# Decoder kernel on one core: first feed-forward part reordered, constant matmuls in TensorE's waits, and another order of the sums in the recurrent stage

### What does this kernel compute?

```python
def act_qdq(x):                       # one scale for the whole tensor
    scale = max(max(|x|) / 32767, 1e-12)
    return clip(round(x / scale), -32768, 32767) * scale
x = act_qdq(layernorm(x))
up = act_qdq(x @ w_up.T);  gate = act_qdq(x @ w_gate.T)      # 384 channels each
sig = clip(round(sigmoid(gate) * 65536), 0, 65535) / 65536
gate = act_qdq(gate * sig);  o = act_qdq(gate * up);  return o @ w_down.T
...
for i in range(4):                    # recurrent stage, 256 channels
    xn = rmsnorm(h, g1[i]);  hid, gate = split(xn @ Whg[i] + bhg[i])
    h = scan(sigmoid(-gate), sigmoid(gate) * g(hid)) @ Wo[i] + bo[i] + h
    h = rmsnorm(h, g2[i]) + h
```

### Which lines change?

In the first feed-forward part the gate is made and quantized first, from three banks of PSUM without a copy; ScalarE copies the up half and does its two rounding passes. The clipping passes of the quantizations go, and the maximum of a column is spread by one matmul whose weights are that column broadcast. The sigmoid's factor of 1/65536 moves into the next scale, and the last quantization and the down matmul go by thirds. `stream(n, at)` issues n matmuls of `ones` by `ident` with 384 columns into a bank that nothing reads afterwards; there are some 80 in all, most of them ahead of waits of TensorE. In the recurrent stage stream 1's sum, addition and norm after the recurrence stand ahead of stream 0's following norm. One projection more precedes the first turn of the row maxima in the second attention. Core of the diff (the other `stream` calls are left out):

```diff
@@ -54,9 +54,9 @@
...
 ATTN0_DVE = {"a_copied": 0, "y0_ready": 2, "ypad_ready": 3, "kv_var": 4, "vcols_ready": 5, "bqs_ready": 6, "qmask_ready": 7, "kv_normal": 8, "vm_ready": 9, "kvm_ready": 10, "f1_abs": 11, "att_ready": 12}
 ATTN0_ACT = {"kv_log": 0, "kv_rstd": 1, "q0_ready": 2, "gelu_ready": 3}
-FFN0_DVE = {"fx_ready": 0, "gate_quant": 1, "fo_ready": 2}
-FFN0_PE = {"ug_made": 0, "fd_made": 2}
-FFN0_ACT = {"gate_copied": 0, "gate_sig": 1}
+FFN0_DVE = {"fx_ready": 0, "gate_read": 1, "gate_quant": 2, "up_sized": 5, "fo_ready": 6}
+FFN0_PE = {"gate_made": 0, "up_made": 3, "fd_made": 4}
+FFN0_ACT = {"up_copied": 0, "gate_sig": 1, "up_quant": 2}
 TAIL_ACT = {"t_log": 0, "t_rstd": 1, "xq_copied": 2}
 TAIL_DVE = {"t_var": 0, "gu_scale": 1, "xq_quant": 2}
...
@@ -638,6 +643,11 @@
                 k = src.shape[0]
                 return pe.transpose(dst, src, idn[0:k, 0:k])
 
+            def stream(n, at):
+
+                for _ in range(n):
+                    mm(bank(at, 384), ones[:, :], ident[:, :].unsqueeze(1).to_broadcast([128, 3, 128]), start=True, stop=True)
+
 
             pe.wait_ge(on("x_loaded"), 16)
             for t in range(TT):
...
@@ -779,6 +789,8 @@
                 a_turn(0, r, 4 + r)
             for r in range(3):
                 a_kproj(0, r, 4 + r)
+            pe.wait_ge(on("attn0_dve"), ATTN0_DVE["vcols_ready"] + 1)
+            stream(6, 0)
             pe.wait_ge(on("attn0_dve"), ATTN0_DVE["kv_normal"] + 1)
             pe.wait_ge(on("k_copied"), 3)
...
@@ -959,7 +972,7 @@
 
             def attend1(src):
                 pe.wait_ge(on("k_ones"), 3)
-                ahead = [0, 2, 3, 5, 6, 8, 9]
+                ahead = [0, 2, 3, 5, 6, 8, 10]
                 for r in range(NR):
                     first_rows(r)
                     for h in range(ahead[r - 1] if r else 0, ahead[r]):
@@ -973,6 +986,9 @@
                     for kt in range(KT):
                         early, late = row_steps(b)
                         scores(b, kt)
+                        if b == 0 and kt < 2:
+                            pe.wait_ge(on("qt_copied1"), 1 + H)
+                            stream(2 - kt, 6)
                         if kt in early and b + 1 < B:
                             row_step(b + 1, early[kt][1])
                         if kt == FLIP and b + 1 < B:
...
@@ -1034,12 +1059,7 @@
             def peak(n):
 
                 pe.wait_ge(on("peak_col"), n + 1)
-                flip(bank(2, 128)[0:1, :], st[:, 0:1]).then_inc(on("peak_turned"), 1)
-                pe.wait_ge(on("peak_one"), n + 1)
-                mm(bank(2, 1, 256), ones[0:1, :], st[0:1, 1:2], start=True, stop=True).then_inc(on("peak_made"), 1)
-
-
-
+                mm(bank(2, 128), peak_of(n).to_broadcast([128, 128]), ident[:, :], start=True, stop=True).then_inc(on("peak_made"), 1)
 
             def x1_turn(weight, first, what, width, rhs):
                 for n in range(8):
...
@@ -1057,19 +1078,25 @@
             pe.wait_ge(on("f0_copied"), 3)
             pe.wait_ge(on("x1_copied"), 1)
             pe.wait_ge(on("x1_copied"), 2)
+            stream(2, 6)
             pe.wait_ge(on("ffn0_dve"), FFN0_DVE["fx_ready"] + 1)
-            for n in range(2):
-                for t in range(3):
-                    last = mm(bank((5, 6, 7, 3, 4, 0)[3 * n + t], N), f0T[:, n, 128 * t:128 * t + 128], Y[:, :], start=True, stop=True)
-                last.then_inc(on("ffn0_pe"), 1)
+            for t in range(3):
+                mm(bank(5 + t, N), f0T[:, 1, 128 * t:128 * t + 128], Y[:, :], start=True, stop=True).then_inc(on("ffn0_pe"), 1)
+            for t in range(3):
+                last = mm(bank((3, 4, 0)[t], N), f0T[:, 0, 128 * t:128 * t + 128], Y[:, :], start=True, stop=True)
+            last.then_inc(on("ffn0_pe"), 1)
             peak(1)
+            stream(2, 1)
+            pe.wait_ge(on("ffn0_dve"), FFN0_DVE["gate_read"] + 1)
             x1_turn(v1_w, 5, "x1_turned", CA, gained)
             peak(2)
+            pe.wait_ge(on("ffn0_act"), FFN0_ACT["up_copied"] + 1)
             for h in range(H):
                 rows = slice(64 * (h % 2), 64 * (h % 2) + 64)
                 at = ((3, 4), (0, 7))[h // 8][h % 2]
                 last = mm(bank(at, CA, 128 * (h // 2 % 4)), q1T[rows, h // 2, :], k1T[rows, h // 2, :], start=True, stop=True)
             last.then_inc(on("kg1_made"), 1)
+            stream(5, 1)
             peak(3)
             pe.wait_ge(on("x1_copied"), 3)
             pe.wait_ge(on("kg1_copied"), 1)
...
@@ -1077,14 +1104,17 @@
                 rows = slice(64 * (h % 2), 64 * (h % 2) + 64)
                 last = mm(bank(4 + 2 * (h % 2) + h // 8, 128, 128 * (h // 2 % 4))[0:CA, :], v1T[rows, h // 2, :], o1_w[rows, h // 2, :], start=True, stop=True)
             last.then_inc(on("vo_made"), 1)
+            stream(1, 1)
             peak(4)
-            pe.wait_ge(on("ffn0_dve"), FFN0_DVE["fo_ready"] + 1)
+            stream(2, 1)
             for t in range(3):
+                pe.wait_ge(on("ffn0_dve"), FFN0_DVE["fo_ready"] + t + 1)
                 last = mm(bank(3, N), f0T[:, 2, 128 * t:128 * t + 128], PM[:, t, :], start=(t == 0), stop=(t == 2))
             last.then_inc(on("ffn0_pe"), 1)
 
 
             norm(3, X[:, :])
+            stream(2, 2)
             pe.wait_ge(on("r_loaded"), 16 * 10)
             pe.wait_ge(on("y_ready"), 2)
             for m in range(2):
...
@@ -1116,13 +1146,14 @@
                     last.then_inc(on("gru_made%d" % s), 1)
 
             tiles = list(enumerate((3, 0, 4, 1, 5, 2)))
+            stream(1, 1)
             sums(0, 0)
             sums(1, 0)
+            stream(1, 2)
             for i in range(L):
-                gates(0, i, tiles[0:2])
                 if i:
                     sums(1, 2 * i)
-                gates(0, i, tiles[2:6])
+                gates(0, i, tiles)
                 gates(1, i, tiles)
                 for k in range(3):
                     gru(0, i, k)
@@ -1130,8 +1161,11 @@
                     gru(1, i, k)
                 sums(0, 2 * i + 1)
                 gru(1, i, 2)
+                stream(1, 2)
+                sums(1, 2 * i + 1)
                 sums(0, 2 * i + 2)
-                sums(1, 2 * i + 1)
+                stream(1, 2)
+            stream(3, 2)
             sums(1, 2 * L)
             for s in range(2):
                 pe.wait_ge(on("hn_ready%d" % s), L + 1)
...
@@ -1446,20 +1484,26 @@
             fn(q1T[:, :, :].rearrange("p t c -> p (t c)"), ps[:, 6 * 512:8 * 512], ACT.Copy).then_inc(on("x1_copied"), 1)
             act.wait_ge(on("x1_turned"), 2)
             fn(k1T[:, :, :], ps[:, 4 * 512:6 * 512].rearrange("p (t c) -> p t c", c=128)[:, :, 0:CA], ACT.Copy, scale=D1 ** -0.5).then_inc(on("x1_copied"), 1)
-            act.wait_ge(on("ffn0_pe"), FFN0_PE["ug_made"] + 2)
+            act.wait_ge(on("ffn0_pe"), FFN0_PE["up_made"] + 1)
             for t, k in enumerate((3, 4, 0)):
-                last = fn(PN[:, t, :], bank(k, N), ACT.Copy)
+                last = fn(PM[:, t, :], bank(k, N), ACT.Copy)
             last.then_inc(on("ffn0_act"), 1)
             act.wait_ge(on("x1_turned"), 3)
             fn(v1T[:, :, :], ps[:, 5 * 512:7 * 512].rearrange("p (t c) -> p t c", c=128)[:, :, 0:CA], ACT.Copy).then_inc(on("x1_copied"), 1)
-            act.wait_ge(on("ffn0_dve"), FFN0_DVE["gate_quant"] + 1)
-            fn(PO[:, :, :], PN[:, :, :], ACT.Sigmoid).then_inc(on("ffn0_act"), 1)
+            for t in range(3):
+                act.wait_ge(on("ffn0_dve"), FFN0_DVE["gate_quant"] + t + 1)
+                last = fn(PO[:, t, :], PN[:, t, :], ACT.Sigmoid)
+            last.then_inc(on("ffn0_act"), 1)
             act.wait_ge(on("kg1_made"), 1)
             for h in range(4):
                 at = (3, 4, 0, 7)[h]
                 last = fn(KG[:, 8 * (h // 2):8 * (h // 2) + 8, :].rearrange("p (j i) c -> p i j c", i=2)[:, h % 2],
                           bank(at).rearrange("p (j c) -> p j c", c=128)[:, :, 0:CA], ACT.Copy)
             last.then_inc(on("kg1_copied"), 1)
+            act.wait_ge(on("ffn0_dve"), FFN0_DVE["up_sized"] + 1)
+            fn(PM[:, :, :], PM[:, :, :], ACT.Identity, scale=peak_of(2, 2), bias=gs[:, 4:5]).then_inc(on("up_rounded"), 1)
+            act.wait_ge(on("up_rounded"), 1)
+            fn(PM[:, :, :], PM[:, :, :], ACT.Identity, bias=gs[:, 5:6]).then_inc(on("ffn0_act"), 1)
             act.wait_ge(on("vo_made"), 2)
             fn(VO[1][:, :, :].rearrange("p (j i) c -> p i j c", i=2), ps[0:CA, 4 * 512:8 * 512].rearrange("p (i j c) -> p i j c", i=2, c=128), ACT.Copy).then_inc(on("vo_copied"), 1)
             act.preload_act_table_set(EXP_LN_SET)
...
@@ -1507,10 +1551,10 @@
                     root(0)
                 squares(0, 2 * i + 1)
                 inverse(0, 2 * i + 1)
+                squares(1, 2 * i + 1)
                 squares(0, 2 * i + 2)
-                squares(1, 2 * i + 1)
+                inverse(1, 2 * i + 1)
                 inverse(0, 2 * i + 2)
```

(105 more changed lines are left out.)

### Where does the old version spend its time?

How to read it: one execution, slowest core, us unless ns; L and a number is a source line. 1 busy time by engine, 2 the same in 40 slices (tenths; PEclk the granted TensorE clock), 3 DMA queues, 4 the chain that set the end, 5 groups by cost and what they waited for, 6 DMA issues and landing times.

```text
span 922.4 us, 10241 instructions
## 1 busy us (share of the span) xinstructions
PE 792.5 (86%) x3568; PEld 569.5 (62%) x3568; DVE 617.5 (67%) x891; ACT 537.7 (58%) x1004; POOL 246.4 (27%) x150
## 2 busy tenths in 40 slices
PE   5566999999999998747777778999999999999952
PEld 2344666566565655434666654788888888888731
DVE  2845889899899963473676756757777677561137
ACT  1333666666665550223677734978979879677311
POOL 4241000000000010000000010667667677678400
PEclk9666999999999999756899868999999999999965
DMA  5515546445435113310000000001001010000000
GB/s 131 132 45 123 114 104 139 107 93 136 112 78 120 41 32 110 130 28 23 1 0 1 1 25 2 27 2 46 21 27 46 2 47 21 2 21 22 1 0 10
DMA packets 48201, 48.95 MB, mean 53 GB/s; under 512 B 32110, under 2 KB 41782, under 8 KB 48149
## 3 DMA queue, kind: packets, MB, share of 16 engines
q1 hardware_dynamic: 42885, 45.71, 20.1%
q10 hardware_dynamic: 5265, 2.60, 1.1%
HBM read 28.67 MB, written 0.50 MB: 32 GB/s over the span
## 4 chain that ended last, share of the span: by engine, by line
PE 68%; DVE 16%; ACT 9%; DMA 3%; issue 2%; POOL 1%; ACTq 0%; POOLq 0%; DVEq 0%
PE ps L900 12%; PE ps L747 12%; PE ps L837 5%; PE ps L711 4%; PE ps L884 4%; PE ps L885 4%; PE ps L886 4%; PE ps L639 4%; PE ps L733 3%; PE ps L922 3%; DMA scratch<-SH 3%; PE ps L1098 2%; DVE MX L1700 2%; PE ps L1106 2%; PE ps L811 1%
## 5 line engine op out<-in xcount | busy, mean ns | idle before, releaser
L629 POOL TENSOR_TENSOR PL<-P,PH 125x896 fp32r<-125x896 f32 x96 | 208.9, 2176 | 117.0 <-ACT PH L1382 116.8
L747 PE MATMUL ps<-prob_room,CX 125*97 125x448 f32 (+1 forms) x384 | 175.8, 540 | 0.0
L1256 ACT ACTIVATE prob_room<-ps,col_top 125x448 f32<-125x448 f32 x192 | 119.7, 632 | 47.8 <-PE ps L733 47.5
L1742 DVE SCALAR_TENSOR_TENSOR prob_room<-prob_room 125x448 f32<-125x448 f32 x192 | 112.2, 618 | 22.5 <-ACT prob_room L1256 16.0
L1673 DVE TENSOR_REDUCE MXC<-ps 128x2 f32<-128x1000 f32 (+1 forms) x77 | 88.3, 1147 | 53.1 <-PE ps L837 53.1
L1379 ACT ACTIVATE P<-ps,col_top 125x896 f32<-125x896 f32 x96 | 96.9, 1009 | 42.0 <-PE ps L886 41.3
L1700 DVE TENSOR_REDUCE MX<-ps 112x1 f32<-112x1500 f32 x64 | 109.3, 1712 | 15.7 <-PE ps L711 14.8
L733 PE MATMUL ps<-QS,KS 98*125 98x224 f32 x384 | 116.8, 387 | 1.2 <-DMA QS<-scratch 1.2
L733 PEld LDWEIGHTS ps<-QS,KS 98*125 98x125 f32 x384 | 71.1, 191 | 58.1 <-issue 47.5
L1382 ACT ACTIVATE PH<-ps,col_top 125x896 fp32r<-125x896 f32 x96 | 96.0, 1000 | 0.0
L711 PE MATMUL ps<-KS,QS 96*112 96x500 f32 x192 | 71.5, 483 | 6.0 <-DVE MX L1700 6.0
(11 more groups left out here) (372 smaller groups left out, 1452.5 us busy)
## 6 DMA issues: line engine op xcount, KB each, us to landing
KS<-KH SPq DMA_DIRECT2D x64, 187.5 KB, 3.8
RB<-scratch SPq DMA_DIRECT2D x14, 448.0 KB, 4.0
KS<-KL SPq DMA_DIRECT2D x32, 187.5 KB, 3.9
raw<-in_ctx_dram SPq DMA_DIRECT2D x8, 562.5 KB
CX<-in_ctx_dram SPq DMA_DIRECT2D x7, 562.5 KB
prob_room<-scratch SPq DMA_DIRECT2D x16, 224.0 KB, 3.1
wide_room<-in_L_attn_Whg_dram SPq DMA_DIRECT2D x4, 768.0 KB, 7.6
prob_room<-in_L_attn_Wo_dram SPq DMA_DIRECT2D x4, 384.0 KB, 8.2
```

Source lines behind the costliest of these rows:

```text
L629: pool.tensor_tensor(PL[g % 3][:, :, :], P1[g % 2][:, :, :], PH[g % 3][:, :, :].bitcast(F32), ALU.subtract).then_inc(on("p_split"), 1)
L747: mm(bank(6 + half, n)[0:CA, :], CX0[b % 4][:, kt, :], P[:, i % PB, 0:n], start=(kt == 0), stop=(kt == KT - 1)).then_inc(on("p_used"), 1)
L1256: fn(P[:, i % PB, 0:HALF], bank(3 + i % SB, HALF)[0:KP, :], ACT.Exp, bias=col_top[0:KP, 0:1]).then_inc(on("p_made"), 1)
L1742: stt(P[:, i % PB, 0:HALF], P[:, i % PB, 0:HALF], TOP_EXP, LB[half][0:KP, :], ALU.min, ALU.max).then_inc(on("p_clipped"), 1)
```

### How long did it take before?

| what | value |
|---|---|
| median of three runs | 921.91 us |
| profiled execution, its time | 924.08 us |
| profiled execution, its span | 922.4 us |
| mean granted TensorE clock | 0.905 of full |
| TensorE matmuls busy | 792.5 us (86%) |
| VectorE busy | 617.5 us (67%) |
| ScalarE busy | 537.7 us (58%) |
| chain that ended last | PE 68%, DVE 16%, ACT 9%, DMA 3% |

### What happened to the run time?

Change in run time: -4.2%.

The changed kernel took 883.63 us, the median of four runs (881.83 to 884.72), against 921.98 us for four runs of the kernel before: a ratio of 0.9583, 95% interval 0.9567 to 0.9599. That is 38.35 us less; 28 were forecast, and the time lies at the lower edge of the forecast range, 883 to 907. The profiled execution's span is 881.5 us, 40.9 less than before.

What follows compares the result with a forecast made beforehand. The prediction took four stages to be bounded by serial chains of small steps; 12 + 6 + 2 + 3 + 1 + 4 = 28 us off 921.9 gave 894 us, taken as 895 for overrunning streams, range 883 to 907.

Steps and rivals of the forecast that it cites:

- the sum for the constant matmuls: Streams in TensorE's waits hold its clock up: 6 us before first attention, norm 2, second attention's lead 3, tail 1.
- The feed-forward part, forecast at 12 us: First feed-forward part, first matmul to update of X, 43.0 us, almost all VectorE's five quantizations; net gain about 12 us.
- up off the path: First feed-forward part: the up half's copy, reduction and rounding, 7.4 us ahead of the gate, move to ScalarE beside it.
- no clipping: First feed-forward part: clipping passes and one of the sigmoid's go, saving about 5 us.
- shorter maxima: First feed-forward part: each maximum loses a trip to TensorE, about 3 us in all.
- a down matmul that overlaps: First feed-forward part: the down matmul overlaps the last pass, saving about 2 us.
- The rounding from PSUM: First feed-forward part, a cost: a rounding that reads PSUM takes 1.56 us as the copy did, not 0.92.
- the sigmoid kept VectorE waiting: First feed-forward part, a cost: the sigmoid waits behind ScalarE's copies, about 4 us.
- forecast to halve: Before the first attention, some eight steps at the lower clock halve, worth 6 us if the streams fit the waits.
- The order of the recurrent stage: Recurrent stage: moving the second stream's second norm forward, less the first stream's delay, saves 1 us a layer, 4 us.
- The strongest way to slower: Roughly 80 streams, 1.6 us each at the lower clock, outlast waits; half, 64 us, gives 958 us; slower 0.04.

### Why the forecast of a faster kernel was right, and its size too small

The main cause of the gain is the granted clock of TensorE, held up by the constant matmuls in its waits: with these left out, and everything else of the change kept, the kernel took 912.75 us instead of 883.63, and the mean granted clock fell from 0.981 to 0.908. So 29.1 of the 38.35 us hang on them. With the old feed-forward part put back alone it took 895.52 us (11.9 more), and with the old order of the recurrent stage alone 886.06 us (2.4 more). The three add to 43.4 us, more than the whole; why is shown only in part, below.

The step that failed is the sum for the constant matmuls: 6 us before the first cross-attention, 2 in the norm ahead of the feed-forward part, 3 in the second attention's lead, 1 in the tail, 12 in all, where leaving them out cost 29.1. By the traces with and without them, 30.4 us apart, the stages that the forecast priced came out near it in sum: 5.5 us up to the first scores of the cross-attention, 4.1 in the norm and the first quantization, 3.5 in the lead, 0.3 in the tail, 13.3 together. What it missed are the stages where it put nothing: 4.5 us in the feed-forward part from its first matmul on, 7.6 in the recurrent stage, 2.6 and 2.4 in the two cross-attentions themselves. The page before pointed at the two largest: a slice is 23 us, and the granted clock of slices 17 to 20 (369 to 461 us) and 23 to 25 (507 to 576 us) is below 9.

```profile
PEclk9666999999999999756899868999999999999965
```

The feed-forward part, forecast at 12 us (up off the path, no clipping, shorter maxima, a down matmul that overlaps), came near that size in part by luck. With the old part put back the profiled execution was 12.5 us longer, but 1.6 of these arise before the part and about 1 in the norm ahead, where the two kernels have the same code. From the first matmul to the update of X, the stretch that was forecast, the windows are, for the kernel before, the changed kernel without its constant matmuls, the one with the old part, and the changed kernel:

```profile
376.69:419.71 43.02, 25.07 (x110) 15.97 (x110) 26.67 (x34) 9.53 (x12) 0.00 (x0) 0.58 0.10 27
378.84:413.24 34.40, 23.43 (x106) 16.01 (x106) 20.57 (x37) 12.65 (x16) 0.00 (x0) 0.61 0.08 22
369.71:409.32 39.61, 30.37 (x130) 18.31 (x130) 26.67 (x35) 9.53 (x12) 0.00 (x0) 0.78 0.15 43
366.70:396.57 29.87, 23.15 (x127) 13.86 (x126) 20.57 (x38) 12.63 (x16) 0.00 (x0) 0.94 0.20 64
```

The new arrangement gave 8.6 us there without the constant matmuls and 9.7 with them; the constant matmuls alone gave 3.4, and both together 13.2. So the two help each other by about 1 us in this stretch; the rest of the surplus is not explained. Of the terms, about 5 us for clipping passes comes out only with the pass of the up half, 0.86 us, which the forecast's 7.4 us for taking that half off the path held already. And the forecast read almost all of the 43.0 us as VectorE's, which was busy for 26.7 of them; that reading left the clock nothing to gain here. What is left beside VectorE is in good part TensorE's. The timeline of the kernel without constant matmuls shows it: a projection that the first maximum waits behind (1.93 us in the kernel before), the gate and up matmuls, and the down matmul.

```profile
372.95 3.57 PE L1069 MATMUL ps<-DG,raw 96*128 96x97 f32 x16
...
378.84 4.07 PE L1084 MATMUL ps<-Y,f0T 128*128 128x448 f32 x6 [1.84 <-DVE Y L1941]
...
408.71 4.50 PE L1112 MATMUL ps<-PM,f0T 128*128 128x448 f32 x6 [2.32 <-DVE PM L1941]
```

The changed kernel, the same matmuls, with the constant ones ahead of the last and the VectorE pass that it awaits:

```profile
362.41 1.92 PE L1069 MATMUL ps<-DG,raw 96*128 96x97 f32 x16
...
366.70 2.42 PE L1084 MATMUL ps<-Y,f0T 128*128 128x448 f32 x6
...
391.04 2.67 PE L649 MATMUL ps<-ident,ones 128*128 128x384 f32 x4
...
393.01 0.45 DVE L1941 TENSOR_SCALAR PM<-PM,st 128x448 f32<-128x448 f32 x1
...
393.52 3.01 PE L1112 MATMUL ps<-PM,f0T 128*128 128x448 f32 x6
```

The three groups shrink from 12.1 to 7.4 us. The rounding from PSUM cost 1.62 us (1.56 forecast), and the sigmoid kept VectorE waiting 3.1 us (about 4 forecast).

The mechanism was not uniform either. Two groups of two 448-column matmuls ahead of the first cross-attention were among those forecast to halve, and stayed at 1.86 us each. The constant matmuls ahead of them ended 1.4 us before TensorE's next step (36.31 to 37.73). That step, 16 matmuls of 56 columns, did shrink, from 3.66 to 2.03 us at a granted clock of 0.95; after it the clock was at the lower of its two levels, 0.50, and the first of the two groups began at 40.48. In the tail the granted clock rose from 0.50 to 0.74 for 0.3 us, as the chain there runs mostly through VectorE (25.0 us busy of 37, the same in both).

The order of the recurrent stage, forecast at 1 us a layer, gave 0.6. The forecast took VectorE's wait for the sum of the second stream's second norm, 2.10 us, from one layer, and that was the longest: in the next two layers of the kernel before it was 1.16, as it was with the old order and the constant matmuls. The new order brings it to 0.43. From ScalarE's table load back from the sigmoids to its load for the next ones a layer took 14.0 us instead of 15.7, 1.8 less. But the gates of the first stream now start after the sum, the sigmoids wait for TensorE three times, and they took 8.9 us instead of 7.5: 1.4 of the 1.8 are lost. That leaves 0.4 at each of three passages between layers; the last layer, which no gates follow, gained 1.5. The forecast had no term for the sigmoids' wait. Putting two gate tiles ahead of the sum again did not win it back: the stage grew from 106.7 to 109.2 us, since ScalarE's table load for the sigmoids, which follows the sum, came later.

The strongest way to slower, constant matmuls that outlast their waits, hardly showed in the changed kernel. In the rows above the constant matmuls ahead of the down matmul end at 393.71 by their modelled end, the pass that the down matmul awaits at 393.46, and the down matmul starts at 393.52: 0.06 us late at most. It is no rule, though. In the kernel with the old feed-forward part the eight instructions ahead of the norm, the same as in the changed kernel, ran 4.5 us instead of 2.8. The norm's first matmul then started 1.7 us after the start of the addition to X that it waits for, instead of 0.7:

```profile
357.27 4.52 PE L649 MATMUL ps<-ident,ones 128*128 128x384 f32 x8
...
359.95 0.63 DVE L1916 TENSOR_TENSOR X<-X,T 128x448 f32<-128x448 f32 x1
...
361.63 0.92 PE L672 MATMUL ps<-X,center 128*128 128x448 f32 x2
```

The Trainium skill ("TensorE: Matmul & The Clock Gate", section "What's actually happening") says that the throttled state is the default and that activity releases it. The traces agree: without constant matmuls the feed-forward stretch ran at a granted clock of 0.58, with them at 0.96.

The Trainium skill's "VectorE: DVE Perf Modes", section "Why PSUM operands drop a tier", has VectorE at its base rate for a float32 operand in PSUM. The trace agrees: rounding 1344 elements took 1.62 us from PSUM and 0.92 from SBUF.

### What carries over to other kernels?

Read the granted clock stage by stage before pricing a change: wherever it is below full and TensorE's matmuls are on the chain, constant matmuls in TensorE's waits can be worth more than rearranging the chain (29.1 us against some 10 for the feed-forward part here), as long as each set ends before the wait does, which can differ from one execution to another. Price them over every such stage, not only where one long matmul is seen slow. Where VectorE's chain bounds a stage, as in the tail, a higher clock gives next to nothing (0.3 us). Before calling a stretch one engine's, add up how long that engine is busy in it: VectorE was for 26.7 of 43.0 us here.

### What did the runs show of the hardware that was not expected?

Shortening VectorE's part alone did nothing for the granted clock of the feed-forward stretch: 0.60 before, 0.58 with the new arrangement and no constant matmuls, 0.82 with the old one and constant matmuls, 0.96 with both. In the recurrent stage 30 more instructions on TensorE (378 to 408) took the clock from 0.90 to 1.00, although its busy time is the same within 0.1 us (89.7 and 89.8): the added work replaced time that the slower matmuls had taken.

The clock also fell where TensorE did not wait. In the kernel with the old feed-forward part TensorE was busy without a gap from 350.00 to 361.63. Ahead of the constant matmuls stood 32 of 56 columns and two of 8. The granted clock was 1.00 up to 357.27 and 0.61 in the eight constant matmuls that follow, the ones that outlast their wait. In the profiled execution of the changed kernel the same sequence kept 1.00. What decides between the two is not shown.

```profile
350.00:357.27 7.27, 7.27 (x48) 5.84 (x46) 1.73 (x1) 0.00 (x0) 0.00 (x0) 1.00 0.00 0
357.27:361.63 4.36, 4.36 (x11) 2.40 (x11) 2.91 (x7) 0.00 (x0) 0.00 (x0) 0.61 0.73 225
```
